# Second attention: the second map's exponentials kept in PSUM

**Profiler page.** The page is one execution under the profiler, slowest core; times in us unless marked ns, Lnnn a source line. Parts: engine busy times, 40 slices in busy tenths (PEclk is TensorE's granted clock), DMA queues, the critical chain, the costliest instruction groups (busy, mean ns, idle before and its releaser), DMA issues.

```text
span 1513.9 us, 30727 instructions
## 1 busy us (share of the span) xinstructions
PE 1334.6 (88%) x10052; PEld 1270.9 (84%) x10052; DVE 1120.7 (74%) x2721; ACT 817.4 (54%) x2584; POOL 379.4 (25%) x279
## 2 busy tenths in 40 slices
PE   6989999999999999995899578777888777999997
PEld 5989989999999999994899577776877776999997
DVE  5778788787878787876555488888888875566665
ACT  4555555555555555553334377676787773333333
POOL 1003333241506051333200023324321223111111
PEclk9999999999999999997999799898999986999999
DMA  6410001010000000021111544243334400100101
GB/s 224 140 38 16 19 0 32 0 32 0 32 0 14 18 14 18 14 73 42 49 56 42 167 126 119 76 125 93 117 95 118 135 8 21 36 21 21 42 21 35
DMA packets 49324, 84.99 MB, mean 56 GB/s; under 512 B 4832, under 2 KB 23824, under 8 KB 49232
## 3 DMA queue, kind: packets, MB, share of 16 engines
q1 hardware_dynamic: 43648, 62.41, 13.7%
q0 software_dynamic: 5488, 22.01, 4.8%
q10 hardware_dynamic: 144, 0.02, 0.0%
HBM read 56.89 MB, written 30.15 MB: 57 GB/s over the span
## 4 chain that ended last, share of the span: by engine, by line
PE 50%; DVE 31%; issue 10%; ACT 5%; DMA 2%; POOL 1%; DVEq 1%; ACTq 0%; POOLq 0%; SPq 0%
PE bank L1286 39%; DVE nmax L1095 6%; DVE work L1113 4%; DVE work L983 2%; DVE nmax L958 2%; DVE raw L976 2%; ACT bank L666 2%; PE bank L1360 2%; DVE qk L950 2%; PE bank L1458 2%; DVE ratio L1107 1%; PE bank L1300 1%; DVE h L898 1%; PE bank L1463 1%; DVE h L896 1%
## 5 line engine op out<-in xcount | busy, mean ns | idle before, releaser
L1286 PE MATMUL bank<-h,W 128*128 128x256 f32 x3360 | 463.8, 289 | 21.7 <-DVE h L898 15.4
L1286 PEld LDWEIGHTS bank<-h,W 128*128 128x128 f32 x3360 | 431.3, 196 | 26.7 <-issue 21.2
L484 POOL TENSOR_TENSOR raw<-raw 128x660 f32<-128x660 f32 x105 | 172.4, 1642 | 298.7 <-DVE raw L976 294.8
L751 ACT ACTIVATE work<-bank,nmax 128x128 f32<-128x128 f32 (+1 forms) x512 | 208.7, 427 | 42.6 <-DVE nmax L1095 42.4
L1095 DVE TENSOR_REDUCE nmax<-bank 128x2 f32<-128x256 f32 (+1 forms) x256 | 129.7, 548 | 68.2 <-PE bank L1463 67.9
L452 POOL TENSOR_TENSOR rstd<-ve,mhalf 128x2 f32<-128x2 f32 x33 | 24.3, 736 | 478.2 <-DVE ve L874 461.3
L1286 PE MATMUL bank<-qk 128*128 128x256 f32 x768 | 118.1, 290 | 26.5 <-DVE work L983 25.8
L653 ACT ACTIVATE qk<-bank 128x512 fp32r<-128x512 f32 x128 | 76.7, 600 | 114.5 <-PE bank L1286 114.5
L666 ACT ACTIVATE bank<-bank,nmax 128x256 f32<-128x256 f32 x256 | 113.8, 444 | 37.1 <-DVE nmax L958 34.9
L1286 PEld LDWEIGHTS bank<-qk 128*128 128x128 f32 x768 | 100.6, 191 | 38.2 <-issue 38.2
L661 ACT ACTIVATE ot<-bank 128x256 fp32r<-128x256 f32 x128 | 49.3, 385 | 147.0 <-PE bank L1286 147.0
(11 more groups left out here) (176 smaller groups left out, 2705.2 us busy)
## 6 DMA issues: line engine op xcount, KB each, us to landing
stack_rows<-qk SPq DMA_DIRECT2D x64, 256.0 KB, 2.9
x_next<-x_steps SPq DMA_DIRECT2D x32, 256.0 KB, 2.8
W<-stack_rows SPq DMA_DIRECT2D x16, 512.0 KB, 4.2
spare<-x_steps POOLq DMA_DIRECT2D x25, 256.0 KB, 3.1
raw<-wqkv SPq DMA_DIRECT2D x12, 512.0 KB, 4.8
x_steps<-xn SPq DMA_DIRECT2D x24, 256.0 KB, 2.1
v<-stack_rows SPq DMA_DIRECT2D x32, 128.0 KB, 4.4
W<-stack_rows SPq DMA_DIRECT2D x32, 128.0 KB, 4.6
```

The costliest lines, as they stand in the source:

```text
L484: nc.gpsimd.tensor_tensor(decoded, decoded, entries(j), ALU.add).then_inc(pchain, 1)
L751: last = nc.scalar.activation(pc[:, i % 2, m, t * P:t * P + keys], scores(i, t)[:, m * keys:(m + 1) * keys], ACT.Exp, bias=nmax1[:, i % 2, ...
L1286: ins = nc.tensor.matmul(ps, w(j, wp), m(j, mp), start=(first and j == 0 and a == 0), stop=(last and j == n - 1 and a == 2), **kw)
```

**Starting point.**

| what | value |
| --- | --- |
| time, median of 3 runs | 1507.06 us (1504.79 to 1509.33) |
| profiled execution, its own time / span | 1515.47 us / 1513.9 us |
| TensorE matmul busy | 1334.6 us (88%) |
| VectorE busy | 1120.7 us (74%) |
| ScalarE busy | 817.4 us (54%) |
| GpSimd busy | 379.4 us (25%) |
| the chain that ended last | PE 50%, DVE 31%, issue 10%, ACT 5% |
| mean granted TensorE clock | 0.946 of full speed |
| exponentials of the second attention | first at 858.2 us, last at 1256.9 us |

**Task.**

```python
scores = jnp.einsum('bhqd,bhkd->bhqk', q, k) * scale
scores = jnp.where(mask, scores, -jnp.inf)          # causal
probs = jax.nn.softmax(scores, axis=-1)
...
A1 = _causal_sdpa(q1, k1, v)
A2 = _causal_sdpa(q2, k2, v)
diff = A1 - lam * A2
```

**Change tried.** The exponentials of the second map go to PSUM, over the scores they are made from, instead of to SBUF. The difference reads its first operand there. The score bank is therefore free only when the difference is done: `e_diff` now counts each tile's difference and TensorE's score matmuls wait for it; `e_exp` counts heads instead of tiles.

```diff
--- before.py
+++ after.py
@@ -173,6 +173,10 @@
         k_all = W[:, K0:K0 + 2048].rearrange("p (g n) -> p g n", g=4)
         q_all = [a.rearrange("p (g i n) -> p g i n", g=2, i=4) for a in (q_first, q_second)]
 
+        def second_map(i, t):
+
+            return scores(i, t)[:, (t + 1) * P:2 * (t + 1) * P]
+
         def scores(i, t):
 
             return bank[(1, 3, 0)[SCORES_IN[i]] if t else (2, 5)[i % 2]]
@@ -334,7 +338,7 @@
         q_rows, k_rows = (stack_dram[n:n + 512, :].rearrange("(a g p) n -> a p g n", a=2, g=2) for n in (0, 512))
         rows_out, zero_ok = sem("rows_out", 8 * 16), sem("zero_ok")
         stack_in = [sem(f"stack_in{half}", 5 * 16) for half in range(2)]
-        e_full, e_max, e_exp, e_diff = sem("e_full", H1), sem("e_max", H1), sem("e_exp", 2 * H1, OFF), sem("e_diff", H1)
+        e_full, e_max, e_exp, e_diff = sem("e_full", H1), sem("e_max", H1), sem("e_exp", H1), sem("e_diff", 2 * H1, OFF)
         e_rec, e_rec1, e_rat = sem("e_rec", 2), sem("e_rec1", H1), sem("e_rat", H1)
         t_full, t_ok, av_done = sem("t_full", H1), sem("t_ok", H1, OFF), sem("av_done", H1, OFF)
         rms_in, rms_ok, d_ok, dt_full, dr_hi, dr_lo = (sem(n) for n in ("rms_in", "rms_ok", "d_ok", "dt_full", "dr_hi", "dr_lo"))
@@ -604,7 +608,6 @@
         @block.scalar
         def _(act):
             act.sem_inc(s_exp, OFF)
-            act.sem_inc(e_exp, OFF)
             act.sem_inc(t_ok, OFF)
             act.sem_inc(v1_ok, OFF)
             act.sem_inc(y_ev, OFF)
@@ -748,11 +751,11 @@
                     for t in range(TT):
                         keys = (t + 1) * P
                         for m in range(2):
-                            last = nc.scalar.activation(pc[:, i % 2, m, t * P:t * P + keys],
-                                                        scores(i, t)[:, m * keys:(m + 1) * keys], ACT.Exp,
+                            dst = second_map(i, t) if m else pc[:, i % 2, 0, t * P:t * P + keys]
+                            last = nc.scalar.activation(dst, scores(i, t)[:, m * keys:(m + 1) * keys], ACT.Exp,
                                                         bias=nmax1[:, i % 2, t, m:m + 1],
                                                         accum_out=den1[:, i, t, m:m + 1])
-                        last.then_inc(e_exp, 1)
+                    last.then_inc(e_exp, 1)
                 if i == PREP_AT and cur:
                     prep(b + 2 * B + 1)
                 if following and i in NARROW_AT:
@@ -819,7 +822,7 @@
                 ins.then_inc(dchain, 1)
                 dve.wait_ge(dchain, seq[0])
 
-            for s_ in (s_norm, qk_lo, pt_lo, o_lo, v_lo, x_moved, d_read, entry, gu_lo, eg_lo, gu_mul, eg_mul, eg_up, cb_lo):
+            for s_ in (s_norm, qk_lo, pt_lo, o_lo, v_lo, x_moved, d_read, entry, gu_lo, eg_lo, gu_mul, eg_mul, eg_up, cb_lo, e_diff):
                 dve.sem_inc(s_, OFF)
 
             link(nc.vector.memset(mod[:, STEPS:, :], 0.0))
@@ -1101,7 +1104,7 @@
                     gate(b + 2 * B - 1)
                 n = i - 1
                 if n >= 0 and cur or n < 0 and prev:
-                    dve.wait_ge(e_exp, at(e_exp, b, 2 * n + 1))
+                    dve.wait_ge(e_exp, at(e_exp, b, n))
                     nc.vector.reciprocal(rden1[:, n % 2, :], den1[:, n % H1, :, 1]).then_inc(e_rec1, 1)
                     dve.wait_ge(e_rec1, at(e_rec1, b, n))
                     nc.vector.scalar_tensor_tensor(out=ratio[:, n % 2, :], in0=den1[:, n % H1, :, 0],
@@ -1111,9 +1114,9 @@
                     for t in range(TT):
                         lo, hi = t * P, t * P + (t + 1) * P
                         last = nc.vector.scalar_tensor_tensor(
-                            out=pc[:, n % 2, 0, lo:hi], in0=pc[:, n % 2, 1, lo:hi],
+                            out=pc[:, n % 2, 0, lo:hi], in0=second_map(n % H1, t),
                             scalar=ratio[:, n % 2, t:t + 1], in1=pc[:, n % 2, 0, lo:hi], op0=ALU.mult, op1=ALU.add)
-                    last.then_inc(e_diff, 1)
+                        last.then_inc(e_diff, 1)
                 for half in range(2):
                     if i == (H1 // 2 + 1, 0)[half] and (cur, prev)[half]:
                         heads = slice(half * H1 // 2, (half + 1) * H1 // 2)
@@ -1452,7 +1455,7 @@
                     if i % 8 == 0:
                         pe.wait_ge(stack_in[i // 8], at(stack_in[i // 8], b, 5 * 16 - 1))
                     for t in (1, 0):
-                        pe.wait_ge(e_exp, at(e_exp, b, 2 * scores_before(i) + 1 if t else 2 * (i - 2)))
+                        pe.wait_ge(e_diff, at(e_diff, b, 2 * scores_before(i) + 1 if t else 2 * (i - 2)))
                         keys = (t + 1) * P
                         for m in range(2):
                             nc.tensor.matmul(scores(i, t)[:, m * keys:(m + 1) * keys],
@@ -1465,7 +1468,7 @@
                     last.then_inc(e_full, 1)
                 n = i - 2
                 if n >= 0 and cur or n < 0 and prev:
-                    pe.wait_ge(e_diff, at(e_diff, b, n))
+                    pe.wait_ge(e_diff, at(e_diff, b, 2 * n + 1))
                     pe.wait_ge(t_ok, at(t_ok, b, n - 1))
                     for k, lo in enumerate((0, P, 2 * P)):
                         last = nc.tensor.transpose(bank[4][:, k * P:(k + 1) * P], pc[:, n % 2, 0, lo:lo + P],
@@ -1595,7 +1598,7 @@
 
 
             tail(0, 1)
-            pe.wait_ge(e_exp, at(e_exp, B - 1, 2 * H1 - 1))
+            pe.wait_ge(e_diff, at(e_diff, B - 1, 2 * H1 - 1))
             router(0)
             tail(2)
             for k in range(EK):
```

**Forecast.** In the second attention no engine alone was taken to set the pace, with the chain mostly on VectorE. An estimated +22 us for the short tile's wait, less 5 us for shorter differences, gave 1524 us, range 1502 to 1545.

**After the run.** New time over old: 1.0196, so slower.

The changed kernel takes 1538.88 us (median of 4 runs, 1536.43 to 1540.49) against 1508.19 us for the kernel before; the ratio is 1.0196, 95% interval 1.0156 to 1.0236, some 30 us slower.

A forecast was written before the change was run, and what follows sets the result against it.

The forecast's parts named there:

- the short tile enters VectorE's loop: Second attention, plain head step: maxima, ratio, first difference and short tile take about 2.5 us, 0.45 us more.
- half of 128 steps: Second attention: other work hides some of the short tile's wait; half the steps lose 0.35 us, +22 us.
- The rival that fell: Second attention, rival from the experiments: PSUM traffic costs the time, so waits without it give 1508 us; no chance given.
- 5 us for shorter differences: Second attention, VectorE: differences that read PSUM could be slightly shorter, 5 us taken off.
- first term: Second attention: the short score tile's new wait for the difference of two heads before, an estimated +22 us.

**Why the prediction held in direction, and which steps of it failed.**

**The main cause.** A head's scores come in two tiles, a short one (t=0, 128 keys for each map) and a long one (t=1, 256 keys), in PSUM banks that are used again two to four heads later. The change makes TensorE wait for VectorE's difference before it may overwrite a score bank. The costliest of these waits is that of head 15's long tile, whose bank was used only two heads earlier, by head 13. With the second map of head 13's long tile alone put back into SBUF, the changed kernel's ratio to the kernel before fell from 1.0196 to 1.0049 (each measured beside runs of the kernel before): 0.0147 of 1508 us is about 22 us of the 30 (by the two intervals 15 to 29). The other cost is the short tile's wait: alone, with no traffic changed, it gave 1.0107, about 16 us. Against both stands a gain: with only long tiles changed, and head 13's left out, the kernel was faster than before, 0.9943.

**Right: the short tile enters VectorE's loop.** The prediction was that the loop of maxima, ratio, first difference and short tile would take about 2.5 us in place of 2.05. The changed kernel's trace has maxima 2.44 us apart in a plain step. That half of 128 steps would lose 0.35 us, 22 us in all, was too much: that wait alone cost 16 us (12 to 21). Steps as tight as the one that it was read from are few: before the change only 26 of 127 distances between maxima were under 2.1 us.

**Missed: the long tile.** The prediction spoke only of the short tile and so put the long tile's later release at nothing. In 14 of 16 heads the difference it waits for is that of three or four heads before; for heads 15 and 1 it is that of two before, as three banks don't go into 16 heads. With the long tile alone changed, TensorE waited eight times, once in each batch, always at head 15, 13.0 us in all, and the ratio was 1.0056; without head 13's part it was 0.9943. The difference, 0.0113 of 1513 us, is 17 us for eight waits (12 to 22, so it doesn't differ from the 22 us in the changed kernel beyond the intervals). At head 1 no wait of the long tile showed; TensorE has other matmuls ahead of its scores there (12 of them, 2.38 us, in one batch of that run).

**Missed: what a wait costs after it ends.** In one batch of the run with the long tile alone changed, a wait of 1.84 us at head 15 delayed the next maxima by 1.29 us (3.33 us between maxima instead of 2.04); eight times that is 10 us of the 17. But TensorE had been nearly idle for 2 us, and its granted clock, 1.00 up to there, stood at 0.50 (1.2 in place of 2.4 GHz) about a microsecond later and came back some 7 us after the wait. The Trainium skill, "TensorE: Matmul & The Clock Gate", section "What's actually happening", lists these two states and says that the engine's recent activity sets which; the rows at 1.00 and 0.50 agree with the two states. In the 10 us from the head step in which TensorE meets this wait the clock was 1.00 in six of eight batches of the kernel before, between 0.62 and 0.72 in all eight of the changed kernel. From one such step to the next, the fourth and the fifth batch took 47.80 us each before. With the long tile alone changed they took 51.26 us, 3.46 us more for one wait, and without head 13's part of that 47.52 and 47.67 us. The first batch of the run with the long tile alone is the comparison: there the wait was 0.93 us, the clock stayed at 1.00, and the batch took 50.96 us against 49.88, 1.08 us more. Not every batch fits so well: the third lost nothing (55.05 us against 55.08), and all seven distances together took 351.39 us before, 363.05 with the long tile alone, and 351.14 without head 13's part. The clock falls without this wait too: without head 13's part it was 1.00 in four of eight batches and 0.54 to 0.72 in the others. So that the clock makes the part beyond the delay is read from these rows, and its share of the 17 us stays open; no run held the clock and kept the wait.

**The rival that fell.** Exponentials written over their scores and differences read from PSUM cost nothing that shows: with both waits but all data in SBUF the kernel had 1.0201, no better than the change itself with 1.0196.

**The gain was too small in the sum, and of another kind.** The prediction took off 5 us for shorter differences. The long tiles without head 13's gave back 0.0057 of 1513 us, almost 9 us (5 to 12). But a difference that isn't held up takes as long with one operand in PSUM as with both in SBUF (medians 477 and 474 ns for 256 columns); on average differences got shorter because stalls fell away, 12.1 us in the changed kernel or 0.09 us a head. What turns this into a gain of time no run shows, and in the changed kernel the gain can't be told from noise (1.0196 against 1.0201 with the data in SBUF).

**How much was luck.** The sum, +22 and -5 us, had a first term too large and a term of about 20 us left out; that is why the time came 15 us above the predicted 1524 us. The short tile's wait gives the sign by itself: without head 15's wait the changed kernel was still at 1.0049, some 7 us slower. The other 22 us came from a wait that the prediction didn't have, so that the time still lay within 1502 to 1545 was in that part luck.

**What to carry to other kernels.**

When a result is left in the buffer of its input, the buffer lives until the result's reader is done; list for every buffer how many steps lie between one use and the next, the wrap of the loop included, because the shortest distance decides and one exception in a batch can cost as much as all regular steps (22 us against 16 here). Price a new wait of TensorE also by the granted clock after it. And look for the part of a change that pays without the wait: here the long tiles whose bank has three heads' time were worth 0.6% when changed alone, while the rest of the change cost 2.5% (1.0196 over 0.9943).

**What the runs showed of the hardware.**

The difference was expected to be only slightly shorter with one operand in PSUM. Over the whole stage, kernel before and kernel after:

```profile
L1113 DVE SCALAR_TENSOR_TENSOR work<-work,ratio 128x256 f32<-128x256 f32 x128 | 67.0, 523 | 0.0
...
L1113 DVE SCALAR_TENSOR_TENSOR work<-work,ratio 128x128 f32<-128x128 f32 x128 | 50.8, 397 | 4.5
```

```profile
L1116 DVE SCALAR_TENSOR_TENSOR work<-bank,ratio,work 128x256 f32<-128x256 f32 x128 | 60.8, 475 | 0.0
...
L1116 DVE SCALAR_TENSOR_TENSOR work<-bank,ratio,work 128x128 f32<-128x128 f32 x128 | 44.9, 351 | 4.5
```

That is 12.1 us less work of VectorE, but not because a plain difference is faster. Shortest, median and longest of them in ns, with the second map of the short tile alone in PSUM and with that of the long tile alone (`work<-bank` has the operand in PSUM, `work<-work` both in SBUF):

```profile
L1117 DVE SCALAR_TENSOR_TENSOR work<-bank,ratio,work x128: 349/351/352, 863.0 to 1287.4; 128x128 f32<-128x128 f32 x128
L1117 DVE SCALAR_TENSOR_TENSOR work<-work,ratio x128: 473/474/2392, 863.2 to 1287.7; 128x256 f32<-128x256 f32 x128
```

```profile
L1117 DVE SCALAR_TENSOR_TENSOR work<-work,ratio x128: 350/351/2518, 861.8 to 1267.6; 128x128 f32<-128x128 f32 x128
L1117 DVE SCALAR_TENSOR_TENSOR work<-bank,ratio,work x128: 470/477/479, 862.0 to 1267.9; 128x256 f32<-128x256 f32 x128
```

The medians are the same either way; what goes is stalls. With both operands in SBUF a difference took up to 2.63 us in the kernel before, with one in PSUM never over 0.48. A stall in the timeline of the kernel before, a pair of differences and the two GpSimd instructions that ran meanwhile:

```profile
945.96 3.76 DVE L1113 SCALAR_TENSOR_TENSOR work<-work,ratio 128x128 f32<-128x128 f32 x2
945.99 1.03 POOL L517 CAST W<-raw 128x1024 fp32r<-128x1024 f32 x1 [4.50 <-DMA raw<-w_gu]
...
947.11 2.33 POOL L518 TENSOR_TENSOR W<-raw,W 128x1024 fp32r<-128x1024 f32 x1
```

The pair ends at 949.72 us, 0.28 us after GpSimd's second instruction (949.44). The Trainium skill, "SBUF — State Buffer", section "Terms", says that VectorE and GpSimd take turns at a shared pair of SBUF ports, held for a whole instruction while the other is blocked; these rows agree with it, and the differences that never stalled have their first operand in PSUM. No run took GpSimd's instruction away.
